# A residual input added in DRAM by accumulating transfers instead of being loaded a second time

### Which function is being tuned?

```python
g_x = maxpool2(conv1x1(x, g_w, g_b)).reshape(b, inter, -1).transpose(0, 2, 1)
theta_x = conv1x1(x, theta_w, theta_b).reshape(b, inter, -1).transpose(0, 2, 1)
phi_x = maxpool2(conv1x1(x, phi_w, phi_b)).reshape(b, inter, -1)
f_div_C = jax.nn.softmax(jnp.einsum('bni,bis->bns', theta_x, phi_x), axis=1)
y = jnp.einsum('bns,bsi->bni', f_div_C, g_x).transpose(0, 2, 1).reshape(b, inter, h, w)
wy = conv1x1(y, W_w, W_b)
mean = wy.mean(axis=(0, 2, 3))
var = ((wy - mean[None, :, None, None]) ** 2).mean(axis=(0, 2, 3))
wy = (wy - mean[None, :, None, None]) * jax.lax.rsqrt(var + BN_EPS)[None, :, None, None]
return wy * bn_gamma[None, :, None, None] + bn_beta[None, :, None, None] + x
```

### What was edited?

For images 3 to 15 the first pass copies x to the output in DRAM, eight copies of 512 KB an image, on the queue that loads x. In the second pass those images load y alone. ScalarE makes the scaled and shifted result of the first 128 channels and VectorE that of the others, each straight into the buffer that held x, and GpSimd issues two accumulating transfers a piece that add it to what the output holds. It starts them once all copies have landed. Images 0 to 2 stay as they were.

```diff
+        COPIED = 1 + IMGS
+        def wait_stored(eng, t, n):
+            if isinstance(t, int) and t == 1:
+                eng.wait_ge(out_done[n], 16 * CH)
+            else:
+                eng.wait_ge(summed[n], (t - 1) * (16 * CH))
...
-            with sp.Fori(1, B) as b:
+            def copy_x(b, k):
+                cols = slice(k * NB, (k + 1) * NB)
+                sp.dma_start(out_v[b, :, :, cols], x_v[b, :, :, cols]).then_inc(x_copied, 16)
+            for b in range(1, COPIED):
                 for i in range(LOADS):
                     load(b, i)
+            with sp.Fori(COPIED, B) as b:
+                for i in range(LOADS):
+                    load(b, i)
+                    if i >= LOADS - K:
+                        copy_x(b, i - (LOADS - K))
...
-            with sp.Fori(1, ROUNDS) as t:
+            for t, n in round_of(1):
+                wait_stored(sp, t, n)
+                load2(t, n, 0)
+            with sp.Fori(2, ROUNDS) as t:
                 for _, n in round_of(t):
-                    sp.wait_ge(out_done[n], t * (16 * CH))
-                    for part in range(CH + 1):
-                        load2(t, n, part)
+                    wait_stored(sp, t, n)
+                    load2(t, n, 0)
...
-                    wait(pe, x_added, before(t, n) * CH + (c - 3))
+                    if isinstance(t, int) and (t == 0 or t == 1 and n < 2):
+                        wait(pe, x_added, before(t, n) * CH + (c - 3))
+                    else:
+                        pe.wait_ge((affine_c0, affine_c1)[c], order(t, n) - 1)
...
+            def affine_half(t, n):        # ScalarE
+                wait_stored(act, t, n)
+                act.wait_ge(wy2_mm, before(t, n) * CH + 1)
+                nc.scalar.activation(x2[n][0], pairs[CH * turn(t, n)], ACT.Identity, bias=bn_shift[:, 0:1],
+                                     scale=bn_scale[:, 0:1]).then_inc(affine_c0, 1)
+            def second(pieces, following):
+                for piece, nxt in zip(pieces, pieces[1:] + [following]):
+                    if nxt:
+                        y2_hi(*nxt)
+                    affine_half(*piece)
...
+            def affine_half(t, n):        # VectorE
+                wait_stored(dve, t, n)
+                dve.wait_ge(wy2_mm, before(t, n) * CH + 2)
+                nc.vector.tensor_scalar(x2[n][1], pairs[CH * turn(t, n) + 1], bn_scale[:, 1:2], bn_shift[:, 1:2],
+                                        ALU.mult, ALU.add).then_inc(affine_c1, 1)
...
+            def add_to_x(t, n):           # GpSimd
+                b, cols = in_dram(t, n)
+                for c in range(CH):
+                    pool.wait_ge((affine_c0, affine_c1)[c], order(t, n) + 1)
+                    pool.dma_start(out_v[b, :, c, cols].rearrange("p (h n) -> p h n", h=2), x2[n][c],
+                                   accum_op=ALU.add).then_inc(summed[n], 16)
+            pool.wait_ge(x_copied, 16 * K * (B - COPIED))
+            with pool.Fori(1, ROUNDS) as t:
+                for piece in round_of(t):
+                    add_to_x(*piece)
+            for piece in LAST:
+                add_to_x(*piece)
```

More of the change, by code:

```diff
@@ L211, in nonlocal_block_kernel @@
         x_added = sem("x_added")
+        x_copied = sem("x_copied")
+        summed = [sem(f"summed{n}") for n in range(NBUF)]
+        affine_c0 = sem("affine_c0")
+        affine_c1 = sem("affine_c1")
         def blk(b, k):
@@ L331, in turn, with order @@
             return (before(t, n) if isinstance(t, int) else n) % 2
+        def order(t, n):
+            return (t - 1) * NBUF + n
+        COPIED = 1 + IMGS
[4 more added lines that the diff above has]
+                eng.wait_ge(summed[n], (t - 1) * (16 * CH))
         def in_dram(t, n):
@@ L405, in _ @@
             sp.wait_ge(y_out, 16 * (B * K))
-            with sp.Fori(1, ROUNDS) as t:
+            for t, n in round_of(1):
+                wait_stored(sp, t, n)
+                load2(t, n, 0)
+            with sp.Fori(2, ROUNDS) as t:
                 for _, n in round_of(t):
-                    sp.wait_ge(out_done[n], t * (16 * CH))
-                    for part in range(CH + 1):
-                        load2(t, n, part)
+                    wait_stored(sp, t, n)
+                    load2(t, n, 0)
             for t, n in LAST:
-                sp.wait_ge(out_done[n], t * (16 * CH))
-                for part in range(CH + 1):
-                    load2(t, n, part)
+                wait_stored(sp, t, n)
+                load2(t, n, 0)
             for n in range(NBUF + NEXTRA):
-                stores = 1 if n >= NBUF else ROUNDS + (n < REST)
-                sp.wait_ge(out_done[n], stores * (16 * CH))
+                sp.wait_ge(out_done[n], 16 * CH)
+            for n in range(NBUF):
+                sp.wait_ge(summed[n], (ROUNDS - 1 + (n < REST)) * (16 * CH))
         @block.tensor
@@ L618, in _ @@
             pe.wait_ge(th_lo_made, B * K)
-            for piece in FIRST[1:]:
+            for piece in FIRST[1:] + round_of(1):
                 output_conv2(*piece)
-            with pe.Fori(1, ROUNDS) as t:
+            with pe.Fori(2, ROUNDS) as t:
                 for piece in round_of(t):
@@ L826, in store, with first_pieces @@
                                   x2[n][c]).then_inc(out_done[n], 16)
-            def second(former, pieces, following):
+            def first_pieces(pieces, following):
+                former = None
                 for piece, nxt in zip(pieces, pieces[1:] + [following]):
-                    if nxt:
-                        y2_hi(*nxt)
+                    y2_hi(*nxt)
                     if former:
@@ L837, in second @@
                     former = piece
+                store(*former)
+            def affine_half(t, n):
[6 more added lines that the diff above has]
+                    if nxt:
+                        y2_hi(*nxt)
+                    affine_half(*piece)
             yT_hi(B - 1, K - 1)
@@ L843, in _ @@
             nc.scalar.activation(bn_tmp[:, 1, :], bn_tmp[:, 0, :], ACT.Sqrt).then_inc(sqrt_done, 1)
[L844 to L848, removed]
+            first_pieces(FIRST, (1, 0))
+            second(round_of(1), (2, 0))
+            with act.Fori(2, ROUNDS) as t:
+                second(round_of(t), (t + 1, 0))
+            second(LAST, None)
         @block.vector
@@ L1151, in add_x, with second @@
                                             ALU.add).then_inc(x_added, 1)
-            def second(pieces, following):
+            def affine_half(t, n):
[3 more added lines that the diff above has]
+                                        ALU.mult, ALU.add).then_inc(affine_c1, 1)
+            def second(pieces, following, finish):
                 for piece, nxt in zip(pieces, pieces[1:] + [following]):
@@ L1156, in second @@
                         y2_lo(*nxt)
[L1157 to L1162, removed]
+                    finish(*piece)
+            second(FIRST, (1, 0), add_x)
+            second(round_of(1), (2, 0), affine_half)
+            with dve.Fori(2, ROUNDS) as t:
+                second(round_of(t), (t + 1, 0), affine_half)
+            second(LAST, None, affine_half)
         @block.gpsimd
```

### What did one profiled run look like?

How to read it: one execution, slowest core, us unless ns; L and a number is a source line. 1 busy time by engine, 2 the same in 40 slices (tenths; PEclk the granted TensorE clock), 3 DMA queues, 4 the chain that set the end, 5 groups by cost and what they waited for, 6 DMA issues and landing times. The chain is left out here.

```text
span 2623.2 us, 40553 instructions
## 1 busy us (share of the span) xinstructions
PE 2386.1 (91%) x10378; PEld 1889.0 (72%) x10378; DVE 2132.6 (81%) x4165; ACT 1782.6 (68%) x2833; POOL 1273.4 (49%) x932
## 2 busy tenths in 40 slices
PE   8999999999999999999999999999999978666655
PEld 6777777878787878787878787878787765544443
DVE  7888888888888888888888888888888876755555
ACT  1767686868585867676767676776768686655554
POOL 4456555656555555555556565656555546000000
PEclk9999999999999999999999999999999989987787
DMA  3213131212122221212121212121313128899999
GB/s 119 93 45 101 45 102 41 92 53 80 55 75 69 68 74 53 84 60 85 60 76 49 93 52 89 52 93 44 101 44 101 41 68 266 299 405 400 399 401 371
DMA packets 167444, 321.13 MB, mean 122 GB/s; under 512 B 11744, under 2 KB 12384, under 8 KB 167264
## 3 DMA queue, kind: packets, MB, share of 16 engines
q1 hardware_dynamic: 114272, 218.79, 24.9%
q10 hardware_dynamic: 52992, 100.68, 10.1%
HBM read 218.76 MB, written 100.66 MB: 122 GB/s over the span
## 5 line engine op out<-in xcount | busy, mean ns | idle before, releaser
L1188 POOL TENSOR_TENSOR ring_lo<-scores,ring_hi 128x512 fp32r<-128x512 f32 x512 | 722.0, 1411 | 514.4 <-ACT ring_hi L654 496.8
L654 ACT ACTIVATE ring_hi<-scores 128x512 fp32r<-128x512 f32 x1016 | 611.4, 623 | 273.0 <-PE ty_ps L429 256.1
L920 DVE TENSOR_SCALAR_CACHE_REDUCE scores<-f_ps 128x512 f32<-128x512 f32 x1024 | 682.5, 683 | 114.2 <-POOL ring_lo L1188 85.7
L927 DVE TENSOR_TENSOR ring_lo<-scores,ring_hi 128x512 fp32r<-128x512 f32 x512 | 535.8, 1047 | 97.5 <-ACT ring_hi L654 94.6
L636 ACT ACTIVATE scores<-scores,neg_max 128x2048 f32<-128x2048 f32 x256 | 511.1, 1997 | 12.4 <-ACT y L685 8.7
L427 PE MATMUL ty_ps<-ring_hi,gn_lo 128*128 128x512 f32 x1024 | 419.6, 410 | 23.9 <-DVE gn_lo L971 13.6
L427 PE MATMUL f_ps<-th_hi,phi_lo 128*128 128x512 f32 x992 | 403.6, 407 | 27.1 <-DVE scores L920 24.1
L428 PE MATMUL ty_ps<-ring_lo,gn_hi 128*128 128x512 f32 x1024 | 403.5, 394 | 0.0
L429 PE MATMUL ty_ps<-ring_hi,gn_hi 128*128 128x512 f32 x1024 | 403.3, 394 | 0.0
L1176 POOL TENSOR_TENSOR xm_lo<-x_raw,xm_hi 128x512 fp32r<-128x512 f32 x192 | 253.4, 1320 | 299.8 <-ACT xm_hi L664 299.8
L429 PE MATMUL f_ps<-th_hi,phi_hi 128*128 128x512 f32 x992 | 389.8, 393 | 0.0
(11 more groups left out here) (141 smaller groups left out, 3984.7 us busy)
## 6 DMA issues: line engine op xcount, KB each, us to landing
x_raw<-x_dram SPq DMA_DIRECT2D x194, 512.0 KB, 3.6
scores<-x_dram SPq DMA_DIRECT2D x126, 512.0 KB, 15.3
out_dram<-scores ACTq DMA_DIRECT2D x126, 512.0 KB, 8.5
y_dram<-y ACTq DMA_DIRECT2D x128, 256.0 KB, 2.0
scores<-y_dram SPq DMA_DIRECT2D x62, 512.0 KB, 15.8
x_raw<-x_dram SPq DMA_DIRECT2D x64, 256.0 KB, 3.1
out_dram<-x_raw ACTq DMA_DIRECT2D x2, 512.0 KB, 8.3
x_raw<-y_dram SPq DMA_DIRECT2D x1, 512.0 KB, 4.3
```

What stands on the lines that cost most here:

```text
L654: nc.scalar.activation(ring_hi[:, slot(j), :], exp_tile(k, j), ACT.Identity).then_inc(p_hi_made, 1)
L920: nc.vector.tensor_scalar(exp_tile(k, j), f_ps[:, j % 4, :], 1.0, None, ALU.mult, ALU.max, accum_out=block_max[:, j, k:k + 1]).then_inc(f_ ...
L927: nc.vector.tensor_tensor(ring_lo[:, slot(j), :], exp_tile(k, j), f32(ring_hi[:, slot(j), :]), ALU.subtract).then_inc(p_lo_dve, 1)
L1188: nc.gpsimd.tensor_tensor(ring_lo[:, slot(j), :], exp_tile(k, j), f32(ring_hi[:, slot(j), :]), ALU.subtract).then_inc(p_lo_pool, 1)
```

### What were the times without the change?

| | |
|---|---|
| time, median of 3 runs | 2621.51 us (2621.34 to 2622.05) |
| profiled execution's own time | 2625.36 us |
| its span | 2623.2 us |
| TensorE busy | 2386.1 us (91%) |
| VectorE busy | 2132.6 us (81%) |
| ScalarE busy | 1782.6 us (68%) |
| GpSimd busy | 1273.4 us (49%) |
| moved by DMA | 321.13 MB |
| granted TensorE clock, mean | 0.965 |

### What was predicted before the run?

The prediction took the kernel from about 2258 us to the end to be bound by transfers. It summed 2621 + 17 (extras of accumulating) + 8 (copies) = 2646 us, range 2525 to 2755.

### What happened to the run time?

The kernel now needs 0.67% more time.

| | before | after |
|---|---|---|
| time, median of 4 runs | 2621.66 us (2621.34 to 2622.05) | 2638.8 us (2635.99 to 2641.83) |
| ratio to before | | 1.0067, 95% interval 1.0052 to 1.0081 |
| profiled execution's own time, span | 2625.36 us, 2623.2 us | 2640.43 us, 2638.7 us |
| GpSimd busy | 1273.4 us | 1399.6 us |

The kernel became 17.1 us slower. First the page of the changed kernel: its queues, the bytes at DRAM, and the chain that ended last; behind it two lines of the page of the kernel before.

What follows compares the result with a forecast made beforehand.

Steps and rivals of the forecast that it cites:

- That the fetch of the old output costs a slot of its own and nothing is won: Second pass: fetching the old output takes another 1.31 us transfer, so a piece still needs five; held likelier, slower 0.58.
- The third case: Second pass: an accumulation runs at less than half of a store's rate, 2700 us and more; no chance of its own given.
- Some 17 us for issuing on GpSimd and for reads and writes that hang on each other: Second pass: extras for 104 GpSimd issues, dependent read and write, and a later last transfer; some 5% of 340 us.
- Copies in the first pass, 8 us: First pass: 104 added copies fit but share the x loads' queue, so a load may come late; 8 us allowed.
- A floor of 4.65 us a piece set by the engines: Second pass: the first twelve pieces, data already there, follow every 4.65 us; taken as the engines' limit.
- the faster rival: Second pass: an accumulating store costs hardly more than a plain one, the engines' pace binds, about 2525 us; faster 0.36.
- 97 us: Second pass: gain over 52 pieces if an accumulation costs one 1.31 us transfer, from 6.5 to 4.65 us each.

### Why was the prediction right, and where its terms were not?

The main cause: the second pass is bound by the DMA engines, and an accumulating transfer of 512 KB occupies them for about two plain ones, so taking x out of the loads and adding it inside the stores leaves the same amount of transfer work. Pieces took 6.63 us after the change and 6.52 us before. With the same transfers as plain stores the kernel took 2492.9 us, with half of them accumulating 2569.2 us, with all of them 2638.8 us: each step of 52 accumulations costs 70 to 76 us, 1.3 to 1.5 us each, and 72 and 73 us if only the second passes of the traces are compared. A plain transfer takes 1.31 us.

- **That the fetch of the old output costs a slot of its own and nothing is won** was the likelier case of the forecast (2646 us, slower), and it held: 2638.8 us. No row priced it, so taking it for the likelier one was a judgement. When only accumulations run they move 206 GB/s, against 402 GB/s for loads and plain stores. The Trainium skill, page "Collectives: The Full Stack", section "The bandwidth ceiling: the fold count and why AG ≠ RS ≠ AR", says of another kind of transfer, the ReduceScatter among cores, that it runs at about half the rate of AllGather not because of the addition but because two sources are read through the same ring. The factor of about two agrees with the trace. Whether the second slot goes to the read, to the addition or to the small packets of GpSimd's queue (1.9 KB with accumulation, 3.6 KB without) no run here tells apart; the plain stores take all three away. The third case, an accumulation at less than half of a store's rate and 2700 us or more, did not come.
- **Some 17 us for issuing on GpSimd and for reads and writes that hang on each other** was near in size by luck and wrong in kind. GpSimd is not in the way: with plain stores from it the stage ran at 411 GB/s. Nor does the later end of the last transfer cost much: the DMA engines lost about 5 us in the last 33 before the change (11.31 MB moved, where 402 GB/s would have moved 13.3) and about 6 us at the end after it. What the forecast missed is the start of the second pass. Before the change the DMA engines loaded x for the next pieces while the first twelve were being computed. Afterwards there is only y to load, and the accumulations that replace the x loads can't start before their pieces are computed; the first one was issued at 2296 us. Between 2228 and 2310 us the DMA engines did 21.9 MB of work (accumulated bytes counted twice) in place of 26.2; the 4.3 MB that are missing take 10.8 us at 402 GB/s. With x loaded again for the first eight of these pieces alone the kernel took 2627.6 us, 11.3 us less.
- **The rest** is a piece that takes slightly longer than five slots: 6.63 against 6.52 us, or 6.62 against 6.54 us between 2330 and 2590 us, and 6.59 us in the kernel that loads x for the first eight pieces. Over 52 pieces that is 3 to 6 us. An accumulation alone isn't dearer than two slots (0.524 MB at 206 GB/s are 2.5 us, two slots 2.6 us); why pieces that mix it with loads of y take longer stays open.
- **Copies in the first pass, 8 us** were sized too high. Alone they cost 2 us (ratio 1.0011, interval 1.0002 to 1.0021). The DMA engines were busy for 20% of a stretch of that pass before and for 27% after, and TensorE for 156.2 of its 160 us both times. The sum of the three measured terms, 11, 3 to 6, and 2 us, is 16 to 19 us against 17.1 us found.
- **A floor of 4.65 us a piece set by the engines**, on which the faster rival (2525 us) was built, was wrong. It was the pace of the first twelve pieces of the kernel before, and what sets it is a round trip between two engines, not the work of one. VectorE adds x to both halves of a piece; ScalarE waits for that to issue the two stores, and only then scales the next piece, for which VectorE waits. The chain of the kernel before shows one round of it (start us, length us, what):

```profile
2250.79 2.37 DVE scores L1150 x2
2253.18 0.38 ACTq L825
2253.59 0.51 ACTq L825
2254.14 1.19 ACT f_ps L818
2255.42 2.36 DVE scores L1150 x2
```

In the changed form each half takes one operation, GpSimd issues the transfers, and ScalarE no longer waits for VectorE before it scales the next piece. With plain stores the engines followed at 3.83 us a piece, TensorE at a granted clock of 0.99 (0.78 in the changed kernel), while the transfers still bound. So had an accumulation cost one slot, not 97 us but about 129 us would have gone (2621.7 to 2492.9 us), to below the lower end of the forecast's range, 2525 us.

### What carries over to other kernels?

A transfer that adds to memory took as long as about two plain ones of its size, and is to be priced so and not by the bytes that the profile counts: here GB/s fell from 402 to 237 at nearly the same pace, and only the share of the DMA engines (1.05 and 1.11) showed that they were as full as before. In a stage bound by transfers, folding a load into an accumulating store won nothing here, although the copy that it needs ran where the DMA engines were mostly idle. Work that could be fetched ahead was turned into work that can only start after the computation, which is to be avoided; at the start of the stage the DMA engines then did 21.9 MB of work in place of 26.2. A pace seen in one stretch is a floor only for the waits of that stretch: the change took away the round trip that made 4.65 us.

### What was not expected of the hardware?

The copies from DRAM to DRAM, 54.5 MB on the very queue that loads x, cost only about 2 us. One issue of an accumulating transfer kept GpSimd for 1.2 us (104 issues, 125.4 us), of a plain store 0.73 us; the accumulating ones went in packets of 1.9 KB and the plain ones in packets of 3.6 KB. The bytes fetched for the addition do not appear in the count of bytes read at DRAM, which stayed at 218.76 MB. The issues on GpSimd with accumulation (count, busy us, mean ns, idle before) and as plain stores (ns min/median/max, 2300 to 2440 us):

```profile
L1267 POOL DMA_DIRECT2D out_dram<-scores x104 | 125.4, 1210 | 263.5 <-ACT scores L875 245.1
```

```profile
L1267 POOL DMA_DIRECT2D out_dram<-scores x77: 725/725/734, 2300.7 to 2439.7; - x77
```
